# First cross-attention of a six-stage perceiver: ScalarE copies the turned queries of two tiles ago ahead of a tile's logarithm instead of behind its exponential

## The chip, the cores and the metric

The kernel runs on one core of one Trainium2 chip. The metric is the device time of one execution in microseconds, median over several executions; lower is better. Engines are named as in the profile: PE is TensorE, ACT is ScalarE, DVE is VectorE, POOL is GpSimd and SP issues DMAs. Each engine works through its own list of instructions in the order of the program, and waits on semaphores where another engine's result is needed.

## The reference, cut to what matters

The whole network is six residual steps on 64 x 32 tokens of 128 channels; the change touches the first half of the first one only.

```python
def _L0_xattn_ref(Q, K, V, wq, wk, wv, wo, ...):      # HEADS = 16, DIM_HEAD = 64
    Qn = _layernorm(Q, ln1_g, ln1_b)
    Kn = _layernorm(K, ln1_g, ln1_b)
    Vn = _layernorm(V, ln1_g, ln1_b)
    q = _split_heads(Qn @ wq, B, Nq)
    ...
    qn = _l2norm(q)
    kn = _l2norm(k)
    attn = jnp.einsum('bhqd,bhkd->bhqk', qn, kn)      # no softmax
    out = jnp.einsum('bhqk,bhkd->bhqd', attn, v)
    ...
x = x + _L0_xattn_ref(_layernorm(x, axis=-1), ctx_1024, ctx_1024, ...)   # 257 context rows
x = x + _L0_attn_ref(...)        # then five more residual steps
```

## The kernel before, in words

The program is a row of blocks, one behind the other; all engines meet at the end of a block. The first block is the function `q_phase`, the preparation of the first cross-attention; the second is `context_loop`, which runs over the context; all later stages follow.

`q_phase` normalises the 2048 tokens in four parts of 512, and then makes the queries in 16 tiles of 128 tokens. A tile t goes through these steps, and the text calls them by these names:

- **queries(t)** (L2197, PE): the tile times wq, 128 tokens x 1024 columns, into the PSUM tile `q_ps[t % 2]`; it may start when scaling(t - 2) has freed that tile.
- **squares(t)** (L2325, ACT): two squares of 512 columns each, into `sq`.
- **sums(t)** (L2431, DVE): two sums over each head's 64 columns, then a small maximum (L2435).
- **log(t)** and the exponential behind it (L2330 and L2332, ACT): the inverse norms of the 16 heads, two small instructions, in function `rsqrt`.
- **scaling(t)** (L2440, DVE): the queries times the inverse norms, from PSUM into `qs`.
- **turn(t)** (L2212, PE): eight transposes of 128 x 128 into the one PSUM tile `t_ps`. It needs scaling(t), and copy(t - 1), which frees `t_ps`.
- **copy(t)** (L2336, ACT, function `keep`): the turned queries, 1024 columns, from `t_ps` into `qn`.

PE's list is queries(t + 2), turn(t), queries(t + 3), turn(t + 1), and so on. DVE's is sums(t), scaling(t), sums(t + 1). ACT's loop runs over t from 2 to 15 and makes squares(t), log(t) and copy(t - 2) in each round; the last two copies stand behind the loop.

Between the tiles' steps stand single steps of other work: the remaining parts of the normalisation (L2315, L2319, L2418 to L2425), the merged value and output weights (L2204, L2341), and the 257th context row with its own small chain of keys, norms and values (L2371 to L2407 on ACT, L2457 to L2482 on DVE, L2218 to L2240 on PE). Of these the 128 small matmuls of `last_values` (L2240) matter here: on PE they stand behind turn(13), and need ACT's copies L2401, which stand in ACT's round 13. Behind them PE has only turn(14), turn(15) and the scores and outputs of that last context row (L2250, L2259) up to the end of the block.

Of the kernel before, what the change touches and what calls it, by code (L numbers as in the profile page):

```python
# [51 lines left out]
def wait_past(eng, sem, value):  # L52

    if isinstance(value, int) and value <= 0:
        return
    eng.wait_ge(sem, value)
# [2056 lines left out]
def q_phase(nc, sem, x_in, consts, dram, entry, w, vec, q_res, qn, wvo, wk_hi, wk_lo, craw, c_loaded):  # L2113


    with ExitStack() as inner:
# [32 lines left out]
        def of(p):  # L2149
            return slice(p * BANK, (p + 1) * BANK)  # L2150

        def ln_bank(p):
            return (t_ps, m_ps)[p // 2][:, p % 2 * BANK:(p % 2 + 1) * BANK]
# [11 lines left out]
        with nc.Block() as block:  # L2165
            @block.sync
            def _(sp):
                sp.dma_start(consts["all"], entry["consts"]).then_inc(c_in, 16)
                for p in range(parts):
                    sp.dma_start(x_in[:, of(p)], entry["x"][:, of(p)]).then_inc(x_loaded[p], 16)  # L2170
                sp.dma_start(w[:, :], dram["xattn_w"][:, X_FIRST:X_FIRST + X_MLP]).then_inc(w_loaded, 16)
                sp.dma_start(ctl[:, :], dram["ctx"][:, CTX - 1, :]).then_inc(l_loaded, 16)
                for j in range(3):
                    sp.dma_start(craw[:, j, :, :].rearrange("p (b i) d -> p b i d", i=CT),
                                 dram["ctx"][2 * j:2 * j + 2, 0:CT * P, :].rearrange("b (p i) d -> p b i d", i=CT)
                                 ).then_inc(c_loaded[j], 16)
# [119 lines left out]
            @block.scalar  # L2296
            def _(act):
                act.dma_start(w0[:, X_WQ:X_WVT], dram["xattn_w"][:, X_WQ:X_WVT]).then_inc(wq_loaded, 16)
                act.dma_start(w0[:, X_WVT:X_FIRST], dram["xattn_w"][:, X_WVT:X_FIRST]).then_inc(wr_loaded, 16)
                nc.scalar.preload_act_table_set(LOG_EXP)  # L2300

                def square_x(p):
                    act.wait_ge(ln_centred, p + 1)
                    nc.scalar.activation(tmp[:, of(p)], q_res[:, of(p)], ACT.Square).then_inc(ln_squared, 1)

                def log_twice(p):
                    act.wait_ge(ln_var, p + 1)
                    nc.scalar.activation(tmp[:, of(p)], ln_bank(p), ACT.Ln, scale=1.0 + 1e-5, bias=eps10).then_inc(ln_log, 1)

                def log_once(p):  # L2310
                    nc.scalar.activation(r1[:, of(p)], ln_bank(p), ACT.Ln, bias=eps5).then_inc(ln_log, 1)

                def exp_twice(p):
                    act.wait_ge(ln_log, (1, 2, 5, 6)[p])
                    nc.scalar.activation(tmp[:, of(p)], tmp[:, of(p)], ACT.Exp, scale=-0.5).then_inc(r12_done, 1)  # L2315

                def exp_once(p):
                    act.wait_ge(ln_log, LOGS)
                    nc.scalar.activation(r1[:, of(p)], r1[:, of(p)], ACT.Exp, scale=-0.5).then_inc(r1_done, 1)  # L2319

                def square(t):
                    for j in range(2):
                        act.wait_ge(q_ready, 2 * t + j + 1)
                        wait_past(act, ss_ready, 2 * (t - 2) + j + 1)
                        nc.scalar.activation(sq[:, t % 2, j * BANK:(j + 1) * BANK], q_ps[t % 2][:, j * BANK:(j + 1) * BANK],  # L2325
                                             ACT.Square).then_inc(q_squared, 1)

                def rsqrt(t):
                    act.wait_ge(ss_kept, t + 1)
                    nc.scalar.activation(rq[:, t % 2, :], rq[:, t % 2, :], ACT.Ln, scale=NORM_SCALE).then_inc(ss_log, 1)  # L2330
                    act.wait_ge(ss_log, t + 1)
                    nc.scalar.activation(rq[:, t % 2, :], rq[:, t % 2, :], ACT.Exp, scale=-0.5, bias=back8).then_inc(rq_done, 1)  # L2332

                def keep(t):
                    act.wait_ge(q_turned, t + 1)
                    nc.scalar.activation(qn[:, :, t * P:(t + 1) * P], t_ps[:, :].rearrange("p (c t) -> p c t", t=P),  # L2336
                                         ACT.Copy).then_inc(qn_kept, 1)

                def keep_wvo(i):
                    act.wait_ge(wvo_ready, i + 1)  # L2340
                    nc.scalar.activation(wvo[:, i::2, :], m_ps[:, :].rearrange("p (h d) -> p h d", d=D), ACT.Copy).then_inc(wvo_kept, 1)  # L2341

                square_x(0)
                square_x(1)
                log_twice(0)
                exp_twice(0)
                square_x(2)
                log_twice(1)
                square_x(3)
                exp_twice(1)  # L2350
                log_once(0)
                log_once(1)
                log_twice(2)
                square(0)
                log_twice(3)
                log_once(2)
                log_once(3)
                rsqrt(0)
                square(1)
                rsqrt(1)  # L2360
                keep_wvo(0)
                for t in range(2, tiles):
                    square(t)
                    rsqrt(t)
                    keep(t - 2)
                    if t == 2:
                        exp_twice(2)
                        keep_wvo(1)
                    if t == 3:
                        act.wait_ge(l_mv, 1)  # L2370
                        nc.scalar.activation(lrstd[:, :], lmv[:, 1:2], ACT.Ln, bias=eps5[0:B]).then_inc(l_log, 1)  # L2371
                        act.wait_ge(l_log, 1)
                        nc.scalar.activation(lrstd[:, :], lrstd[:, :], ACT.Exp, scale=-0.5).then_inc(l_rstd, 1)
                        exp_twice(3)
                    if t == 5:
                        exp_once(0)
                    if t == 6:
                        act.wait_ge(l_turned, 1)
                        act.wait_ge(l_cleared, 2)
                        nc.scalar.activation(kn_last[:, :], m_ps[:, 0:B], ACT.Copy).then_inc(l_cols, 1)  # L2380
                        nc.scalar.activation(kn_cols[:, :, 16:32], m_ps[:, 0:B].rearrange("p (g b) -> p g b", b=16),
                                             ACT.Copy).then_inc(l_cols, 1)
                    if t == 7:
                        exp_once(1)
                    if t == 8:
                        act.wait_ge(l_keys, 1)
                        nc.scalar.activation(kl[:, :], m_ps[0:B, :], ACT.Square).then_inc(l_squared, 1)
                    if t == 9:
                        act.wait_ge(l_kept, 1)
                        nc.scalar.activation(rl[:, :], rl[:, :], ACT.Ln, scale=NORM_SCALE).then_inc(l_nlog, 1)  # L2390
                        act.wait_ge(l_nlog, 1)
                        nc.scalar.activation(rl[:, :], rl[:, :], ACT.Exp, scale=-0.5, bias=back8[0:B]).then_inc(l_rn, 1)
                    if t == 10:
                        exp_once(2)
                    if t == 11:
                        exp_once(3)
                    if t == 13:
                        act.wait_ge(l_kturned, 1)
                        for j in range(2):
                            r = slice(XDH * j, XDH * (j + 1))  # L2400
                            nc.scalar.activation(k_cols[r, :, :, j, :], m_ps[r, 0:XC * B].rearrange("p (c g b) -> p c g b", g=LGROUPS, b=16),  # L2401
                                                 ACT.Copy).then_inc(l_kcols, 1)
                    if t == 14:
                        nc.scalar.activation(wk_hi[:, :], w0[:, X_WK:X_WK + XH * XDH], ACT.Copy).then_inc(wk_high, 1)
                keep(tiles - 2)
                act.wait_ge(vl_ready, 1)
                nc.scalar.activation(vl[:, :, :], m_ps[:, :].rearrange("p (n d) -> p n d", d=D), ACT.Copy).then_inc(vl_kept, 1)  # L2407
                keep(tiles - 1)
# [1108 lines left out]
```

## Time and profile before

| what | us |
|---|---|
| median of 3 executions | 2696.42 |
| lowest and highest | 2693.63 and 2698.3 |
| span of the profiled execution, first to last instruction | 2695.9 |
| preparation block ends, context loop begins (in that execution) | 110.66 |

The profiled execution has no device time of its own beside its span; its span lies 0.5 us under the median of the three. The preparation is about 4% of the whole time. The page's shares of busy time run over all stages, so they say little of it; the rows below are cut to the block.

### The profile page before, as it was taken

Reading aid. Unit: us, or ns where it says so; the run is one execution under the profiler, and the core shown is the slowest. Engines: PE = TensorE matmul, PEld = TensorE weight load, DVE = VectorE, ACT = ScalarE, POOL = GpSimd, SP = SyncE. Lnnn points to the kernel's source line nnn. Section 1 sums busy time; section 2 is a strip of 40 time slices with the busy share of each in tenths; the row PEclk is TensorE's granted clock in tenths of the full one; section 3 lists DMA queues with packets and bytes.
Section 4 is the critical chain, followed back from the end, with each engine's and each line's share of the span. In section 5 each row is a group of like instructions: output and inputs, shape, how many; then the busy total and the mean of one; then the engine's idle time right before and its main releaser. Section 6 shows DMA issues by size and latency. Waiting matters only on the chain. (4 is left out here: it accounts for less than half of the span.)

```text
span 2695.9 us, 29165 instructions
## 1 busy us (share of the span) xinstructions
PE 2436.8 (90%) x9278; PEld 1363.3 (51%) x9278; DVE 2145.5 (80%) x2841; ACT 1883.0 (70%) x2673; POOL 790.8 (29%) x466
## 2 busy tenths in 40 slices
PE   7799999999889999999999999999966899756998
PEld 3466666665334444444444444444423677454776
DVE  5687777774599999999999999999957888486454
ACT  5465555554588899898889989888856677435444
POOL 0111111110244444444444444444400000000554
PEclk9899999999999999999999999999986899977999
DMA  2000000000100100101010010100000011320211
GB/s 72 13 17 16 16 17 20 17 5 8 79 1 0 40 0 0 40 0 39 0 40 0 0 39 0 40 0 1 0 12 23 24 47 39 88 47 14 80 64 47
DMA packets 40927, 67.74 MB, mean 25 GB/s; under 512 B 15128, under 2 KB 31832, under 8 KB 39640
## 3 DMA queue, kind: packets, MB, share of 16 engines
q1 hardware_dynamic: 40512, 64.13, 7.2%
q10 hardware_dynamic: 288, 2.10, 0.2%
q8 instruction: 58, 0.95, 0.2%
q14 instruction: 69, 0.57, 0.1%
HBM read 60.91 MB, written 5.31 MB: 25 GB/s over the span
## 5 line engine op out<-in xcount | busy, mean ns | idle before, releaser
L251 PE MATMUL a_ps<-a_x,a_w 128*128 128x512 f32 x1536 | 695.4, 597 | 25.7 <-DVE a_kf L599 13.0
L251 PEld LDWEIGHTS a_ps<-a_x,a_w 128*128 128x128 f32 x1536 | 291.5, 191 | 405.0 <-issue 368.0
L774 POOL TENSOR_TENSOR a_den<-a_qf,a_ksum 128x1024 f32<-128x1024 f32 x128 | 271.0, 2117 | 511.1 <-DVE a_qf L592 474.5
L777 POOL TENSOR_TENSOR a_num<-a_qf,a_kvsum 128x1024 f32<-128x1024 f32 x128 | 294.8, 2303 | 186.0 <-DVE a_kvsum L617 185.9
L2690 ACT ACTIVATE x_sqk<-x_b_k 128x512 f32<-128x512 f32 x256 | 152.9, 597 | 156.0 <-PE x_b_k L2602 149.7
L2766 DVE TENSOR_REDUCE x_rn<-x_sqk 128x8 f32<-128x512 f32 x256 | 174.4, 682 | 105.0 <-ACT x_sqk L2690 101.0
L262 PE MATMUL a_ps<-a_att,a_w 128*128 128x512 f32 x480 | 215.8, 592 | 0.0
L592 DVE SCALAR_TENSOR_TENSOR a_qf<-a_eq,a_qf 128x1024 f32<-128x1024 f32 x128 | 195.4, 1526 | 1.7
L2583 POOL TENSOR_TENSOR x_kn<-x_craw,x_w 128x256 f32<-128x256 f32 x64 | 46.9, 733 | 503.0 <-DVE x_craw L2755 481.4
L445 ACT ACTIVATE a_den<-a_den,consts 128x1024 f32<-128x1024 f32 x128 | 147.0, 1148 | 55.2 <-POOL a_den L774 55.2
L599 DVE SCALAR_TENSOR_TENSOR a_kf<-a_ek,a_ps 128x1024 f32<-128x1024 f32 x128 | 155.6, 1215 | 28.5 <-ACT a_ps L441 23.8
L611 DVE SCALAR_TENSOR_TENSOR a_ek<-a_ps,a_w,a_kf 128x1024 f32<-128x1024 f32 x128 | 163.2, 1275 | 10.7 <-PE a_ps L251 10.6
L440 ACT ACTIVATE a_ek<-a_ps,a_w 128x1024 f32<-128x1024 f32 x128 | 142.2, 1111 | 37.9 <-PE a_ps L251 31.8
L2602 PE MATMUL x_b_k<-x_wk_hi,x_kt_hi 128*128 128x512 f32 x256 | 159.8, 624 | 4.7 <-DVE x_kt_lo L2761 4.7
L624 DVE SCALAR_TENSOR_TENSOR a_att<-a_num,a_den 128x1024 f32<-128x1024 f32 x128 | 155.7, 1216 | 5.3 <-ACT a_den L447 4.3
L433 ACT ACTIVATE a_eq<-a_ps,a_w 128x1024 f32<-128x1024 f32 x128 | 142.0, 1110 | 23.5 <-PE a_ps L251 15.1
L605 DVE TENSOR_REDUCE a_ksum<-a_kf 128x32 f32<-128x1024 f32 x128 | 155.2, 1212 | 1.1
L617 DVE TENSOR_REDUCE a_kvsum<-a_ek 128x32 f32<-128x1024 f32 x128 | 155.2, 1212 | 0.5
L1437 POOL TENSOR_TENSOR m_hid_lo<-m_hid,m_hid_hi 128x1024 fp32r<-128x1024 f32 (+1 forms) x43 | 102.6, 2397 | 175.8 <-ACT m_hid_hi L1393 175.8
L262 PEld LDWEIGHTS a_ps<-a_att,a_w 128*128 128x128 f32 x480 | 91.2, 190 | 114.8 <-issue 114.8
L434 ACT ACTIVATE a_qf<-a_ps,a_w 128x1024 f32<-128x1024 f32 x128 | 142.3, 1112 | 0.0
L2616 PE MATMUL x_b_y<-x_sc,x_kn 128*128 128x512 f32 x256 | 139.9, 630 | 0.5 <-DVE x_sc L2776 0.5
(423 smaller groups left out, 5211.1 us busy)
## 6 DMA issues: line engine op xcount, KB each, us to landing
a_w<-layers SPq DMA_DIRECT2D x8, 2577.0 KB, 9.2
x_craw<-ctx SPq DMA_DIRECT2D x32, 256.0 KB, 2.7
y_cx<-ctx_t SPq DMA_DIRECT2D x16, 512.0 KB, 3.7
m_wb<-m_scratch SPq DMA_DIRECT2D x16, 512.0 KB, 3.8
n_w<-experts SPq DMA_DIRECT2D x8, 544.0 KB, 5.0
x_w<-xattn_w ACTq DMA_DIRECT2D x1, 1536.0 KB, 9.4
x_all<-x_t SPq DMA_DIRECT2D x4, 256.0 KB, 9.4
t_scratch<-t_q_t SPq DMA_DIRECT2D x4, 256.0 KB, 3.5
```

The costliest lines, as they stand in the source:

```text
L251: last = nc.tensor.matmul(bank(tile, j), col(par, part * HK + u * P, P), x[:, t0:t0 + BANK], start=True, stop=True)
L262: last = nc.tensor.matmul(bank(tile_t, j), col(par, C_WO + c * D, D), bank(att[:, half, c, :], j), start=(c == 0), stop=(c == CH - 1))
L592: nc.vector.scalar_tensor_tensor(out=qf[:, b, :], in0=eq[:, b, :], scalar=1.0, in1=qf[:, b, :], op0=ALU.add, op1=ALU.add).then_inc(q_feat, 1)
L599: nc.vector.scalar_tensor_tensor(out=kf[:, b, :], in0=ek[:, b, :], scalar=1.0, in1=tile_k[:, :], op0=ALU.min, op1=ALU.add).then_inc(k_feat, 1)
L605: nc.vector.tensor_reduce(ksum[:, b, :], by_batch(kf[:, b, :]), AX_X, ALU.add).then_inc(k_summed, 1)
L611: nc.vector.scalar_tensor_tensor(out=ek[:, b, :], in0=tile_v[:, :], scalar=bias(par, C_BV + u), in1=kf[:, b, :], op0=ALU.add, op1=ALU.mult ...
L617: nc.vector.tensor_reduce(kvsum[:, b, :], by_batch(ek[:, b, :]), AX_X, ALU.add).then_inc(kv_summed, 1)
L624: nc.vector.scalar_tensor_tensor(out=att[:, half, c, :], in0=num[:, b, :], scalar=1.0, in1=den[:, b, :], op0=ALU.mult, op1=ALU.mult).then_ ...
L774: nc.gpsimd.tensor_tensor(by_batch(den[:, b, :]), by_batch(qf[:, b, :]), bcast(ksum[:, b, :], S), ALU.mult).then_inc(d_ready, 1)
L777: nc.gpsimd.tensor_tensor(by_batch(num[:, b, :]), by_batch(qf[:, b, :]), bcast(kvsum[:, b, :], S), ALU.mult).then_inc(n_ready, 1)
L2602: last = nc.tensor.matmul(b_k[n % 2][:, :], a[:, b % 4, t], k[:, f], start=(p == 0), stop=(p == 2))
L2766: nc.vector.tensor_reduce(rn[:, b % 4, 8 * c:8 * c + 8], sqk[:, n % 2, :].rearrange("p (h d) -> p h d", d=XDH), AX_X, ALU.add).then_inc(n_ ...
```

## The change

In ACT's loop, `keep(t - 2)` moves up by one place, from behind `rsqrt(t)` to ahead of it. No instruction is added or removed, no other engine's list is touched, and no DMA stands in the moved step.

```diff
                 for t in range(2, tiles):
                     square(t)
+                    keep(t - 2)
                     rsqrt(t)
-                    keep(t - 2)
                     if t == 2:
                         exp_twice(2)
                         keep_wvo(1)
```

ACT's list at the loop's first two rounds, before. Here `x_pa0` and `x_pa1` are `q_ps`, `x_pa2` is `t_ps`, and `x_pa3` is a fourth PSUM tile:

```order
L2325 ACTIVATE x_sq<-x_pa0 128x512 x2
L2330 ACTIVATE x_rq<-x_rq 128x16
L2332 ACTIVATE x_rq<-x_rq,consts 128x16
L2336 ACTIVATE x_qn<-x_pa2 128x8x128
L2315 ACTIVATE x_tmp<-x_tmp 128x512
L2341 ACTIVATE x_wvo<-x_pa3 128x8x128
L2325 ACTIVATE x_sq<-x_pa1 128x512 x2
L2330 ACTIVATE x_rq<-x_rq 128x16
L2332 ACTIVATE x_rq<-x_rq,consts 128x16
L2336 ACTIVATE x_qn<-x_pa2 128x8x128
```

The same place with the change:

```order
L2325 ACTIVATE x_sq<-x_pa0 128x512 x2
L2336 ACTIVATE x_qn<-x_pa2 128x8x128
L2330 ACTIVATE x_rq<-x_rq 128x16
L2332 ACTIVATE x_rq<-x_rq,consts 128x16
L2315 ACTIVATE x_tmp<-x_tmp 128x512
L2341 ACTIVATE x_wvo<-x_pa3 128x8x128
L2325 ACTIVATE x_sq<-x_pa1 128x512 x2
L2336 ACTIVATE x_qn<-x_pa2 128x8x128
L2330 ACTIVATE x_rq<-x_rq 128x16
L2332 ACTIVATE x_rq<-x_rq,consts 128x16
```

The copy L2336 now stands right behind the two squares, and the logarithm L2330 behind the copy.

ACT's list at rounds 13 and 14, before, with the copies L2401 that `last_values` needs:

```order
L2325 ACTIVATE x_sq<-x_pa1 128x512 x2
L2330 ACTIVATE x_rq<-x_rq 128x16
L2332 ACTIVATE x_rq<-x_rq,consts 128x16
L2336 ACTIVATE x_qn<-x_pa2 128x8x128
L2401 ACTIVATE x_k_cols<-x_pa3 64x32x16 x2
L2325 ACTIVATE x_sq<-x_pa0 128x512 x2
L2330 ACTIVATE x_rq<-x_rq 128x16
L2332 ACTIVATE x_rq<-x_rq,consts 128x16
L2336 ACTIVATE x_qn<-x_pa2 128x8x128
L2404 ACTIVATE x_wk_hi<-x_w0 128x1024
```

The same place with the change:

```order
L2325 ACTIVATE x_sq<-x_pa1 128x512 x2
L2336 ACTIVATE x_qn<-x_pa2 128x8x128
L2330 ACTIVATE x_rq<-x_rq 128x16
L2332 ACTIVATE x_rq<-x_rq,consts 128x16
L2401 ACTIVATE x_k_cols<-x_pa3 64x32x16 x2
L2325 ACTIVATE x_sq<-x_pa0 128x512 x2
L2336 ACTIVATE x_qn<-x_pa2 128x8x128
L2330 ACTIVATE x_rq<-x_rq 128x16
L2332 ACTIVATE x_rq<-x_rq,consts 128x16
L2404 ACTIVATE x_wk_hi<-x_w0 128x1024
```

Here copy(12), the last L2336 of the piece, moves from behind log(14) to ahead of it, and copy(11) likewise in the round before; the steps between the rounds keep their places.

## Rows read from the trace of the kernel before

**Rows 1.** The page: its first line, and one group (busy, mean ns of one).

```profile
span 2695.9 us, 29165 instructions
...
L2766 DVE TENSOR_REDUCE x_rn<-x_sqk 128x8 f32<-128x512 f32 x256 | 174.4, 682 | 105.0 <-ACT x_sqk L2690 101.0
```

**Rows 2.** Timeline, end of the block: start us, us, engine, line, operation [idle before].

```profile
110.66 1.28 ACT L2673 ACT_TABLE_LOAD   x1 [12.97 <-PEq L2165]
```

**Rows 3.** Windows, one stretch of the tiles: busy time per engine, granted clock.

```profile
36.00:48.00 12.00, 8.28 (x38) 4.46 (x37) 9.90 (x17) 8.54 (x19) 0.00 (x0) 1.00 0.01 2
```

**Rows 4.** Waits from 26 to 100 us: total us, times, longest.

```profile
DVE x_rq L2431 <- ACT x_sq L2325: 7.4, 10, 1.5
```

**Rows 5.** Timeline, round 14 and PE's turn(13) behind it.

```profile
81.31 1.19 ACT L2401 ACTIVATE x_k_cols<-x_pa 64x512 f32<-64x512 f32 x2
...
82.46 1.88 PE L2197 MATMUL x_pa<-x_w,x_xq 128*128 128x512 f32 x4
82.53 1.09 ACT L2325 ACTIVATE x_sq<-x_pa 128x512 f32<-128x512 f32 x2
...
83.23 1.28 DVE L2431 TENSOR_REDUCE x_rq<-x_sq 128x8 f32<-128x512 f32 x2 [1.47 <-ACT x_sq L2325]
...
84.75 0.22 ACT L2330 ACTIVATE x_rq<-x_rq 128x16 f32<-128x16 f32 x1 [1.14 <-DVE x_rq L2435]
...
85.22 1.00 ACT L2336 ACTIVATE x_qn<-x_pa 128x1024 f32<-128x1024 f32 x1
85.34 1.23 DVE L2440 TENSOR_TENSOR x_qs<-x_pa,x_rq 128x1024 f32<-128x1024 f32 x1 [0.62 <-ACT x_rq L2332]
86.12 1.04 ACT L2404 ACTIVATE x_wk_hi<-x_w 128x1024 fp32r<-128x1024 f32 x1
...
86.36 1.06 PE L2212 MATMUL x_pa<-consts,x_qs 128*128 128x128 f32 x8 [2.02 <-ACT x_qn L2336]
```

**Rows 6.** Timeline, rounds 7 to 12: sums that waited for squares, and their neighbours.

```profile
50.61 1.09 ACT L2325 ACTIVATE x_sq<-x_pa 128x512 f32<-128x512 f32 x2
...
51.74 1.28 DVE L2431 TENSOR_REDUCE x_rq<-x_sq 128x8 f32<-128x512 f32 x2 [0.29 <-ACT x_sq L2325]
...
55.84 1.28 DVE L2431 TENSOR_REDUCE x_rq<-x_sq 128x8 f32<-128x512 f32 x2 [0.76 <-ACT x_sq L2325]
...
60.31 1.28 DVE L2431 TENSOR_REDUCE x_rq<-x_sq 128x8 f32<-128x512 f32 x2 [0.54 <-ACT x_sq L2325]
...
62.42 1.22 DVE L2440 TENSOR_TENSOR x_qs<-x_pa,x_rq 128x1024 f32<-128x1024 f32 x1 [0.62 <-ACT x_rq L2332]
...
63.56 1.20 DVE L2477 TENSOR_REDUCE x_rl<-x_kl 64x16 f32<-64x1024 f32 x1
...
66.13 1.28 DVE L2431 TENSOR_REDUCE x_rq<-x_sq 128x8 f32<-128x512 f32 x2 [1.17 <-ACT x_sq L2325]
...
74.59 1.28 DVE L2431 TENSOR_REDUCE x_rq<-x_sq 128x8 f32<-128x512 f32 x2 [0.16 <-ACT x_sq L2325]
```

**Rows 7.** Timeline, rounds 2 and 3.

```profile
29.10 1.29 PE L2212 MATMUL x_pa<-consts,x_qs 128*128 128x128 f32 x8
...
30.91 0.21 ACT L2330 ACTIVATE x_rq<-x_rq 128x16 f32<-128x16 f32 x1 [0.96 <-DVE x_rq L2435]
...
32.30 1.98 PE L2197 MATMUL x_pa<-x_w,x_xq 128*128 128x512 f32 x4
...
34.12 1.04 PE L2212 MATMUL x_pa<-consts,x_qs 128*128 128x128 f32 x8
...
34.39 1.28 DVE L2431 TENSOR_REDUCE x_rq<-x_sq 128x8 f32<-128x512 f32 x2 [1.27 <-ACT x_sq L2325]
...
35.91 0.22 ACT L2330 ACTIVATE x_rq<-x_rq 128x16 f32<-128x16 f32 x1 [0.99 <-DVE x_rq L2435]
```

**Rows 8.** Windows of PE alone during `last_values`: us, PE busy (instructions), granted clock.

```profile
88.00:89.00 1.00, 1.00 (x26) 0.50 0.00 0
...
91.00:92.00 1.00, 1.00 (x42) 0.98 0.08 16
```

**Rows 9.** Timeline, `last_values` and turn(14).

```profile
87.36 5.37 PE L2240 MATMUL x_pa<-x_wvo,x_kn_cols 128*32 128x128 f32 x128
...
92.66 1.09 PE L2212 MATMUL x_pa<-consts,x_qs 128*128 128x128 f32 x8
```

## The prediction

> **What bounds the kernel now.** The page gives the span, 2695.9 us [rows 1]. Its chain of waits reaches back only into the last stage, so I read the preparation by itself, first the timeline at the block's end: ACT goes on at 110.66 after 12.97 us of nothing to do, released by the meeting of all engines [rows 2]. So whatever the block's last work gains passes whole to everything behind it; nothing else bridges the blocks.
>
> Within the block the windows show no engine full: from 36 to 48 us DVE is busy 9.90 of 12, ACT 8.54, PE 8.28 [rows 3]. The waits say who is late: DVE's sums wait for ACT's squares, 7.4 us in 10 waits [rows 4], and ACT's log waits in turn for DVE's sums, 1.14 in the round shown below [rows 5]. Each tile is thus a circle over ACT and DVE, and the 7.4 are the most that an earlier start of the squares can give back inside the tiles.
>
> One tile is read in full, round 14 [rows 5]. Squares to first sum: 83.23 - 82.53 = 0.70. First sum to log: 1.52. Log to copy: 0.47. Copy to ACT's next instruction: 0.90. Log to scaling: 0.59. Scaling to DVE's next instruction: 63.56 - 62.42 = 1.14 [rows 6]; DVE's next starts 0.08 ahead of the end listed. From these come two rounds. ACT's: 0.70 + 1.52 + 0.47 + 0.90 = 3.59 plus the single steps that stand in ACT's round. DVE's: 1.52 + 0.59 + 1.14 = 3.25 plus its own single steps. The longer sets the pace, and where ACT's does, the sums show a wait.
>
> **The change, part by part.** The copy is 1.00 us long and is neither added nor removed; it goes from one place of ACT's list to another.
>
> *Where it lands.* Behind the squares ACT is idle for 1.14 us until the log's input is there [rows 5]. The copy can start about 1.0 after the squares' start (two squares take 1.09) and lets ACT go 0.90 later, at 1.9; the log is due at 0.70 + 1.52 = 2.22. So the copy costs nothing, with 0.3 to spare, if turn(t - 2) is done by then. It is: turn(t - 2) waits for copy(t - 3), now done 2.0 after squares(t - 1), and for queries(t) ahead of it on PE. Scaling(t - 2) ends 1.82 behind its log and queries take 1.88 [rows 5], so turn(t - 2) starts some 3.8 after log(t - 2), that is 2.8 after squares(t - 1), and ends 1.04 later; a round of 3.25 puts that 0.6 behind the start of squares(t), 0.4 ahead of the copy. Without the cover it would cost 0.90 per tile.
>
> *Where it doesn't fit: rounds 2 and 3.* Turn(0) ends at 30.39, so copy(0) holds log(2) until about 30.42 + 0.90 = 31.32 instead of 30.91. That is lost again without harm, since queries(3) hold the squares of tile 3 until 34.28 anyway. Turn(1) ends at 35.16, and log(3) comes at 35.19 + 0.90 = 36.09 instead of 35.91 [rows 7]. From there on DVE sets the pace and carries this **loss of 0.19**.
>
> *What the tiles gain.* ACT's round falls to 2.69 plus its single steps. DVE then waits only where ACT's single step exceeds DVE's own by over 3.25 - 2.69 = 0.56. I go through the 7.4 us. The waits of rounds 2 and 3 (1.27 in the latter [rows 7]) come from PE and stay; so does that of round 10, 1.17 [rows 6], where ACT waits for DVE's sums of the last context row; that of round 15 lies behind turn(13) and off the path. Rounds 7, 8, 9 and 12 lose theirs: 0.29 + 0.76 + 0.54 + 0.16 = 1.75 [rows 6], and 4 x 0.08, since DVE's next instruction then starts ahead of the listed end: **2.07**. Round 14 waited 1.47 behind copy(11) and L2401, which takes 1.22 (81.31 to 82.53) [rows 5]; the 1.22 stays, the copy's **0.90** goes. Sum at the sums of tile 14: 2.07 + 0.90 - 0.19 = 2.78.
>
> *What turn(13) gains.* From sums(14) to turn(13) were 86.36 - 83.23 = 3.13, with PE idle for 2.02 until copy(12), which stood behind log(14) [rows 5]. Now copy(12) ends 1.0 + 1.00 after squares(14) and turn(13) could start 0.14 later, which is 2.14 - 0.70 = 1.44 behind sums(14). Queries(15) come out the same: scaling(13) ends 1.82 behind log(13), a handover of 0.1 (estimate) and 1.88 make 3.80; sums(14) stand 0.47 + 1.22 + 0.70 = 2.39 behind that log; 1.41. **Gain 3.13 - 1.44 = 1.69.** Behind turn(13) stands `last_values`, and PE works through to the block's end; the other engines' steps there (scaling(15), its copies) were done before PE came to them. So the path gains 2.78 + 1.69 = 4.47. The lower bound takes out round 7: its squares start at 50.61, so the sums were due at 51.31 and DVE was free at 51.45, yet they began at 51.74; the copy did not cause that 0.29, and without its 0.37 the gain is 4.1. I take **4.3**.
>
> *PE's clock.* `last_values` ran partly at the lower level: 26 instructions in a microsecond at a granted 0.50, and 42 at 0.98 [rows 8]. It took 87.36 to 92.66, 5.30 us; all at the upper level it would be 128 / 42 = 3.05 [rows 9]. The clock fell just after PE's idle 2.02. With turn(13) right behind queries(15), that gap becomes some 1 us, between turn(12) and queries(15). If the clock holds, 2.2 are saved, of which I count 2.1; if it falls all the same, or if other executions of before had not lost it there, nothing. The profile is one execution and the three times differ by 4.7, so I take the middle, **1.0**. On this the Trainium skill ("TensorE: Matmul & The Clock Gate", What's actually happening) says that the monitor behind the clock runs on by itself and is not restarted by a kernel, so that the place of a fall differs between runs; no run shown here bears on that. By it the middle would be right, and the sum the same.
>
> *Other prices.* The copy now lies beside the sums instead of the scaling. No row shows these sums beside a copy; the nearest is the same sum in the context loop, where ACT works beside it, at a mean of 682 ns [rows 1]. Two of those, overlapped by 0.08, make 1.28, as here [rows 5], so I take nothing for it. No DMA, no POOL or SP work moves.
>
> **Sum.** 4.3 + 1.0 = 5.3, against the profiled span 2695.9 - 5.3 = 2690.6; the median lies 0.5 above the span: **2691.1**. That is 0.197%, right at the 0.2% (5.4 us) that a measurement of this kernel can about tell from no change.
>
> **Rivals.**
>
> *PE holds the pace* (gain small). Freed rounds of 3.25 leave PE's 1.82 + 1.04 = 2.86 per tile (32.30 to 34.12, and a turn) [rows 7] little room; where the clock falls to half, 5.7 exceeds either round, and before and after run alike. Against it: the granted clock is 1.00 from 36 to 48 us [rows 3]. With a third of the gain left, 1.5: 2694.9.
>
> *The copy holds the log* (slower). If turn(t - 2) ends over 1.3 after squares(t), the log waits behind the copy in every round, not in two. At round 2's price of 0.41 in rounds 3 to 14, 12 x 0.41 = 4.9, and with no wait recovered: 2701.3; with the whole copy exposed, 12 x 0.90 = 10.8. Against it: the 0.7 that my walk leaves. The Trainium skill ("PSUM — Partial Sum Buffer", Engine vs sequencer instructions) says that ScalarE's queue is strictly first in, first out; by that alone the log pays for every copy ahead of it. Before the log ACT is idle anyway [rows 5], which that rule leaves out.
>
> *The whole copy leaves the path* (larger). 12 x 0.90 = 10.8: 2685.6. Against it: DVE waited for squares only 7.4 us in all [rows 4].
>
> **Chances.** My forecast 0.72, with times of its own from 2695.9 - 4.47 - 2.1 + 0.5 = 2689.8 to 2692.3; a little over half of that, 0.40, lies beyond 0.2%. PE's pace 0.16, the slower rival 0.07, the larger 0.05. So faster 0.45, same 0.48, slower 0.07. The range goes from 2688.4, 1.4 of scatter below the forecast's best, to 2694.9, where PE's pace ends.
>
> **What would show it.** The block should end at 106.4, or about 104.3 with the clock held; before the log, ACT's idle should shrink from 1.14 to about 0.3, the copy standing in it; the sums' waits should vanish in rounds 7, 8, 9 and 12 and stay at about 0.6 in round 14; log(3) should come 0.2 late; turn(13) should follow queries(15) without a gap. The prediction is wrong if ACT waits for PE ahead of the copies in most rounds, if DVE still waits for squares in rounds 8 and 9, or if the gain at the block's end is not found in the whole time.

## The result, and the profile after

The changed kernel takes 2692.84 us (median of 20 executions, 2688.05 to 2696.84), the kernel before, run beside it, 2698.13 (20 executions, 2692.25 to 2701.98). The ratio is 0.9981, 95% interval 0.9975 to 0.9988: 5.3 us between the medians, 3.2 to 6.7 by the interval. The interval does not reach down to zero; in size the gain is the 0.2% that the prediction named as about the least that can be told.

The timeline of the changed kernel, for the end of the block ([rows 5, 9, 2] before):

```profile
79.50 1.09 ACT L2325 ACTIVATE x_sq<-x_pa 128x512 f32<-128x512 f32 x2
79.78 1.96 PE L2197 MATMUL x_pa<-x_w,x_xq 128*128 128x512 f32 x4 [1.01 <-DVE x_qs L2440]
80.19 1.28 DVE L2431 TENSOR_REDUCE x_rq<-x_sq 128x8 f32<-128x512 f32 x2 [0.56 <-ACT x_sq L2325]
80.47 1.03 ACT L2336 ACTIVATE x_qn<-x_pa 128x1024 f32<-128x1024 f32 x1
...
81.64 1.06 PE L2212 MATMUL x_pa<-consts,x_qs 128*128 128x128 f32 x8
81.72 0.22 ACT L2330 ACTIVATE x_rq<-x_rq 128x16 f32<-128x16 f32 x1 [0.22 <-DVE x_rq L2435]
...
82.64 3.93 PE L2240 MATMUL x_pa<-x_wvo,x_kn_cols 128*32 128x128 f32 x128
...
86.49 1.09 PE L2212 MATMUL x_pa<-consts,x_qs 128*128 128x128 f32 x8
...
104.49 1.28 ACT L2673 ACT_TABLE_LOAD   x1 [12.97 <-PEq L2165]
```

Copy(12) stands in what was ACT's idle time: of the 1.14 us ahead of the log 0.22 are left, and the log still comes 1.53 behind the sums. Turn(13) follows queries(15) without a gap, 1.45 behind sums(14) instead of 3.13. The block ends at 104.49 instead of 110.66, but this execution also comes to sums(2) 1.36 later (30.29 against 28.93), so the fit with the 104.3 of the forecast is chance. Counted from sums(2) the block is 7.53 shorter here.

The timeline for rounds 2, 3 and 7 to 10 ([rows 6, 7] before):

```profile
30.29 1.28 DVE L2431 TENSOR_REDUCE x_rq<-x_sq 128x8 f32<-128x512 f32 x2 [0.24 <-ACT x_sq L2325]
...
34.39 1.28 DVE L2431 TENSOR_REDUCE x_rq<-x_sq 128x8 f32<-128x512 f32 x2 [0.36 <-ACT x_sq L2325]
...
35.91 0.21 ACT L2330 ACTIVATE x_rq<-x_rq 128x16 f32<-128x16 f32 x1
...
51.34 1.27 DVE L2431 TENSOR_REDUCE x_rq<-x_sq 128x8 f32<-128x512 f32 x2
...
54.59 1.27 DVE L2431 TENSOR_REDUCE x_rq<-x_sq 128x8 f32<-128x512 f32 x2
...
58.43 1.27 DVE L2431 TENSOR_REDUCE x_rq<-x_sq 128x8 f32<-128x512 f32 x2
...
64.25 1.28 DVE L2431 TENSOR_REDUCE x_rq<-x_sq 128x8 f32<-128x512 f32 x2 [1.17 <-ACT x_sq L2325]
```

The waits ahead of sums(7), (8) and (9) are gone, that of round 10 has stayed at 1.17. Round 3 is not as forecast: its wait fell from 1.27 to 0.36, and log(3), forecast 0.2 late, starts 5.62 after sums(2), where it started 35.91 - 28.93 = 6.98 after them in the first profile of before. The waits from 26 to 100 us, in total, number and longest, show who is late now:

```profile
ACT x_rq L2330 <- DVE x_rq L2435: 12.5, 14, 1.7
PE x_pa L2197 <- DVE x_qs L2440: 9.6, 9, 1.7
...
DVE x_rq L2431 <- ACT x_sq L2325: 2.6, 5, 1.2
```

DVE waits 2.6 us for squares instead of 7.4 [rows 4]; what is left lies in rounds 2, 3, 10, 14 and 15, so the wait of round 12 is gone too. PE's queries now wait for DVE's scaling.

All profiles in one table; each number is the difference of two starts in the timeline, in us ("end" is the first instruction of the context loop on ACT):

| profile | sums(2) to sums(3) | sums(3) to sums(14) | sums(14) to turn(13) | turn(13) to turn(14) | turn(14) to end | sums(2) to end |
|---|---|---|---|---|---|---|
| before, first | 5.46 | 48.84 | 3.13 | 6.30 | 18.00 | 81.73 |
| before, second | 5.01 | 48.94 | 3.14 | 4.62 | 18.01 | 79.72 |
| before, third | 5.47 | 48.85 | 3.13 | 6.29 | 18.00 | 81.74 |
| before, fourth | 5.01 | 48.85 | 3.13 | 4.62 | 18.01 | 79.62 |
| changed, first | 4.10 | 45.80 | 1.45 | 4.85 | 18.00 | 74.20 |
| changed, second | 4.10 | 45.82 | 1.45 | 4.62 | 18.00 | 73.99 |
| changed, third | 4.10 | 45.80 | 1.45 | 4.63 | 18.00 | 73.98 |
| tiles_only | 5.22 | 46.24 | 3.13 | 4.63 | 18.00 | 77.22 |
| tail_only | 5.34 | 48.94 | 1.44 | 4.63 | 18.00 | 78.35 |
| head_only | 4.09 | 48.85 | 3.13 | 6.23 | 18.01 | 80.31 |
| q15_twice | 5.30 | 48.97 | 3.14 | 4.62 | 18.00 | 80.03 |
| hold | 8.06 | 79.55 | 2.84 | 4.83 | 18.00 | 113.28 |
| before_fill | 5.00 | 47.13 | 3.14 | 6.23 | 18.01 | 79.51 |
| after_fill | 4.09 | 41.56 | 1.45 | 4.63 | 18.00 | 69.73 |

The four profiles of before end 80.70 after sums(2) in the mean, the three of the changed kernel 74.06: the block gains 6.6 us. Two of the four (first and third) had PE's clock at its lower level in round 2 and at `last_values`; the other two and the three changed ones had it at the upper level in both places. Among those the block gains 79.67 - 74.06 = 5.6 (means of two and of three), so about 1.0 of the 6.6 hangs on which executions happened to be profiled.

Outside the block the executions scatter: from its end to the end of the span they take 2583.5 to 2585.2 before and 2583.5 to 2589.3 changed. The gain of 5.3 in the whole time has 6.6 inside its interval. Over all 14 profiles that stretch takes 2581.0 to 2590.8, and the longest has the old order (before_fill), so a difference of this size comes without the change; that the changed order costs nothing behind the block is not shown.

### The profile page after: what moved, and what is told of

Same layout as the page of the kernel before. It is cut to its first block and busy times, and to the rows that moved or that the text cites. A ratio compares the mean times of both kernels' runs of the same rounds, so it can differ in the third digit from the quotient of the medians.

```text
span 2693.8 us, 29165 instructions
## 1 busy us (share of the span) xinstructions
PE 2436.4 (90%) x9278; PEld 1364.6 (51%) x9278; DVE 2145.0 (80%) x2841; ACT 1884.0 (70%) x2673; POOL 791.2 (29%) x466
```

## The experiments

Behind each name stand the ratio to the kernel before, run beside it, its 95% interval, and the two medians. The edits of tiles_only, tail_only, hold and head_only are shown against the changed kernel.

**tiles_only** (0.9979, 0.9969 to 0.9989; 2690.15 against 2696.71 us).

```diff
-                    keep(t - 2)
+                    if t < 14:
+                        keep(t - 2)
                     rsqrt(t)
+                    if t >= 14:
+                        keep(t - 2)
```

> The copy stands ahead of the logarithm in rounds 2 to 13 and behind the exponential in rounds 14 and 15. Theory (the copy's 0.90 us leaves ACT's round, DVE then sets the pace): sums(14) as early as in the changed kernel, some 2.8 to 3.0 us ahead of before measured from sums(3); turn(13) again 3.1 us behind sums(14) with PE idle for about 2 us ahead of it; block end about 2.8 us earlier than before plus whatever the clock does; time 2.5 to 3.5 us under before. Rival (what the change gains lies in the last two rounds alone): sums(14) where it was, time as before.

Sums(3) to sums(14) takes 46.24, 2.6 to 2.7 less than before and 0.4 short of the changed kernel's 45.80, and turn(13) stands 3.13 behind sums(14) again, so the rounds gain by themselves. The block is 80.70 - 77.22 = 3.5 shorter than before in the mean. The whole time moves by 6.6 between the medians (3.0 to 8.4), more than the 2.5 to 3.5 expected and more than the whole change gave: the medians are too coarse to share out the gain, and the parts rest on the block.

This execution also shows what the prediction had walked through for rounds 2 and 3. In the windows PE's clock is at the lower level there (us, busy time per engine, clock):

```profile
28.00:30.00 2.00, 2.00 (x7) 1.14 (x6) 1.62 (x3) 1.64 (x3) 0.00 (x0) 0.50 0.00 0
```

as it was in the first profile of before, and not in the second (PE alone, first and second):

```profile
26.00:30.00 4.00, 4.00 (x10) 0.57 0.00 0
26.00:30.00 4.00, 4.00 (x23) 1.00 0.00 0
```

The timeline of tiles_only has copy(0) and copy(1) waiting for PE:

```profile
30.63 1.02 ACT L2336 ACTIVATE x_qn<-x_pa 128x1024 f32<-128x1024 f32 x1 [0.70 <-PE x_pa L2212]
...
35.40 1.02 ACT L2336 ACTIVATE x_qn<-x_pa 128x1024 f32<-128x1024 f32 x1 [0.28 <-PE x_pa L2212]
...
36.32 0.21 ACT L2330 ACTIVATE x_rq<-x_rq 128x16 f32<-128x16 f32 x1
...
36.90 1.23 DVE L2443 TENSOR_TENSOR x_qs<-x_pa,x_rq 128x1024 f32<-128x1024 f32 x1 [0.85 <-ACT x_rq L2332]
...
83.73 1.06 PE L2212 MATMUL x_pa<-consts,x_qs 128*128 128x128 f32 x8 [1.59 <-ACT x_qn L2336]
```

Log(3) comes late and scaling(3) waits 0.85 instead of 0.62: the loss that was put at 0.19 is 0.23 here. In the last row PE waits 1.59 for copy(12), where about 2 was expected.

**tail_only** (0.9992, 0.9983 to 1.0001; 2694.14 against 2696.71).

```diff
+                    if t >= 14:
+                        keep(t - 2)
                     rsqrt(t)
-                    keep(t - 2)
+                    if t < 14:
+                        keep(t - 2)
```

> The copy stands ahead of the logarithm in rounds 14 and 15 only. Theory: the tiles up to sums(14) keep the waits of before (7.4 us in 10), turn(13) stands 1.4 us behind sums(14) instead of 3.1, a gain of 1.7; with PE's gap ahead of last_values closed, last_values takes 3.9 us instead of 5.3 where the clock had fallen, so 1.7 to 3.2 us under before. Rival (the rounds of the tiles make the gain): time as before within 0.5 us.

In the timeline turn(13) follows sums(14) after 1.44, while the wait ahead of those sums is the 1.47 of before:

```profile
83.47 1.28 DVE L2434 TENSOR_REDUCE x_rq<-x_sq 128x8 f32<-128x512 f32 x2 [1.47 <-ACT x_sq L2325]
...
84.91 1.06 PE L2212 MATMUL x_pa<-consts,x_qs 128*128 128x128 f32 x8 [0.34 <-ACT x_qn L2336]
```

The 1.7 of the tail is there by itself and adds to the rounds' gain. The sums wait 6.4 us in all, not the 7.4 expected, because the count takes in round 15, where the wait is 0.28 instead of the 1.19 of before. The whole time moves by 2.6 us between the medians, which its interval does not tell from nothing.

**q15_twice** (0.9997, 0.9989 to 1.0006; 2695.75 against 2696.71). On the kernel before:

```diff
                 def queries(t):
                     ...
                     wait_past(pe, q_scaled, t - 1)
+                    if t == tiles - 1:
+                        for j in range(2):
+                            nc.tensor.matmul(q_ps[t % 2][:, j * BANK:(j + 1) * BANK], xq[:, t * P:(t + 1) * P],
+                                             w0[:, X_WQ + j * BANK:X_WQ + (j + 1) * BANK], start=True, stop=True)
                     for j in range(2):
                     ...
```

> The order of before, but PE makes queries(15) twice in a row (the same numbers), which fills the 2 us for which it waited for copy(12). Nothing on the path moves: squares(15) start 2.7 us after queries(15) end in before. Theory on the clock: PE has no gap of 2 us ahead of last_values, the granted clock stays at 1.00 there and last_values takes 3.9 us instead of 5.3; the block ends up to 1.4 us earlier, time 0 to 1.4 us under before, depending on how often before loses the clock there. Rival (the clock's fall there has nothing to do with the gap): last_values 5.3 us as before, time the same or some tenths more.

**before_again**, **before_third**, **before_fourth**: the kernel before, unchanged, for further profiles.

> The kernel before once more, for a second profile. If the place of the clock's fall is the program's, the clock falls again at last_values and it takes 5.3 us; if it differs between executions, it may take 3.9 us here, and the falls in other stages stand elsewhere too. The order of waits in the tiles is the same in either case: sums wait for squares some 7 us in 26 to 100 us.

> The kernel before, a third profile, to count how often the clock falls at last_values: it did in the first (5.4 us), not in the second (3.7 us). If the fall comes by chance of its place, either may come; sums(3) to turn(13) 52.0 us within 0.2 in any case.

> The kernel before, a fourth profile, for the same count: last_values 3.7 or about 5.3 us; sums(3) to turn(13) 52.0 us within 0.2 in any case.

Windows of PE alone (us, busy, clock), the first profile of before:

```profile
87.00:91.00 4.00, 4.00 (x79) 0.58 0.00 0
```

and q15_twice:

```profile
84.00:87.00 3.00, 2.69 (x10) 1.00 0.00 0
87.00:91.00 4.00, 4.00 (x131) 1.00 0.01 4
```

With the gap filled (0.31 is left ahead of turn(13)) the clock held. But it held in the second and fourth profile of before too, where turn(13) to turn(14) is 4.62 with the gap in place, so one profile of q15_twice shows little. Over all profiles but hold, whose clock was low already ahead of turn(13): the kernels with PE's 2.0 us gap ahead of turn(13) (before, head_only, before_fill) lost the clock at `last_values` in 4 of 6 executions; those where the gap is 1.6 or less (changed, tiles_only, tail_only, q15_twice, after_fill) in 0 of 7. So a fall at this place was seen behind the gap of 2.0 alone, and not each time, and the price is 6.30 - 4.62 = 1.68. That the gap causes it is likely by this count, not shown. The timed runs of q15_twice (1.0 under before between the medians) cannot tell its share of that from none.

The other expectations for the kernel before came out: sums(3) to turn(13) took 51.97 to 52.08 in all four profiles, and the sums' waits were 7.1 us in the second.

**after_again**, **after_third**: the changed kernel, for further profiles.

> The changed kernel once more, for a second profile. Theory: the clock is held at last_values again (about 3.9 us), the sums' waits for squares total about 2 to 3 us in 26 to 100 us, sums(3) to turn(13) take the same 47.2 us within 0.3, and the falls of the clock in later stages stand elsewhere than in the first profile. Rival: last_values at 5.3 us, the gain there being chance.

> The changed kernel, a third profile: last_values 3.7 to 3.9 us if the closed gap holds the clock, sums(2) to turn(13) 51.4 us within 0.2 where PE's clock is full in rounds 2 and 3.

Up to turn(13) the block came out so, within 0.03 us of the first profile. From turn(13) to turn(14) both take 0.2 less than the first (4.62 and 4.63 against 4.85). The granted clock was 1.00 there in all three, so this is not the clock's doing; the reason stays open. The falls of the clock in later stages, expected elsewhere, stand in much the same stretches, and differ in whether they come and how long they last: from 280 to 295 us the mean clock is 0.77, 0.77 and 0.89 in the three, from 215 to 232 it is 1.00, 1.00 and 0.80.

**hold** (1.0126, 1.011 to 1.0141; 2730.42 against 2696.9).

```diff
                     square(t)
-                    keep(t - 2)
+                    if t == 2:
+                        keep(0)
+                    if 2 <= t <= 13:
+                        keep(t - 1)
+                    if t == 15:
+                        keep(13)
                     rsqrt(t)
```

> The copy of one tile ago, instead of two, stands between a tile's squares and its logarithm (rounds 3 to 13). Theory: a copy ahead of the log costs nothing only because turn(t - 2) is done by then. Turn(t - 1) ends about 4.84 us after log(t - 1) (scaling 1.82, handover 0.1, queries 1.88, turn 1.04), and the copy's 0.90 follows, so the log's round becomes about 5.8 us instead of a mean of 4.2; turn(13) about 15 to 18 us later, time 12 to 18 us over before. Rival (the copy is hidden wherever it stands, since ACT is idle ahead of the log): within 3 us of the changed kernel.

It cost 33.5 us, twice the forecast. The timeline of one round:

```profile
43.54 3.75 PE L2197 MATMUL x_pa<-x_w,x_xq 128*128 128x512 f32 x4 [2.91 <-DVE x_qs L2445]
...
47.09 1.92 PE L2212 MATMUL x_pa<-consts,x_qs 128*128 128x128 f32 x8
49.04 1.02 ACT L2336 ACTIVATE x_qn<-x_pa 128x1024 f32<-128x1024 f32 x1 [5.00 <-PE x_pa L2212]
49.96 0.21 ACT L2330 ACTIVATE x_rq<-x_rq 128x16 f32<-128x16 f32 x1
```

The copy waits 5.00 us for its turn, and the log stands behind it. PE in turn waits for DVE's scaling, 2.91 us in nine of these rounds, and its clock falls, in this window to a mean of 0.78:

```profile
60.00:90.00 30.00, 20.23 (x55) 9.82 (x54) 13.57 (x22) 11.77 (x26) 0.00 (x0) 0.78 0.00 0
```

Queries take 3.75 in the round shown instead of 1.96. A round then takes 6 to 8 us, and 9.4 in round 10, instead of the 5.8 worked out at the upper level. The slower rival of the prediction is real, one tile further on.

**after_fill** (0.9962, 0.9948 to 0.9975; 2685.56 against 2696.9). DVE's loop, on the changed kernel; `single(t)` holds the steps that stood behind scaling(t):

```diff
                 for t in range(2, tiles):
                     norm(t)
+                    if t - 1 not in (2, 9):
+                        single(t - 1)
                     scale(t)
-                    if t == 2:
                     ...
+                    if t in (2, 9, 15):
+                        single(t)
```

> The changed kernel, and DVE's single steps of rounds 3 to 6, 8 and 10 to 12 moved from behind a tile's scaling into the 0.62 us for which DVE waits for log and exponential of the next tile. Theory (with the copy away DVE sets the pace): about 0.6 us is saved at each of 8 places, 4 to 5 us less what ACT's or PE's rounds then hold back; time 2 to 4.5 us under the changed kernel, 7 to 10 under before. Rival (PE, at 2.86 us of work per tile, holds the pace already): time as the changed kernel's within 1 us, with DVE's waits for squares growing by what was moved.

**before_fill** (0.9996, 0.9987 to 1.0005; 2695.4 against 2696.9): the same edit on the kernel before.

> The same DVE edit on the kernel before. Theory (there ACT's round of 3.59 us plus its single steps holds the pace in most rounds): only rounds 4, 5, 6, 10 and 12, where DVE's round was the longer, give something back, by the differences of the two rounds 0.55 + 0.38 + 0.42 + 0.27 + 0.26 = 1.9 us; the sums' waits for squares grow by 2 to 3 us. Time 1 to 2 us under before, clearly less than the same edit gives the changed kernel. Rival (DVE's work sets the pace in both): the same 4 to 5 us in both.

The timeline of after_fill, round 12:

```profile
70.23 0.17 DVE L2435 TENSOR_SCALAR x_rq<-x_rq 128x16 f32<-128x16 f32 x1
70.31 0.69 DVE L2425 TENSOR_TENSOR x_q_res<-x_q_res,x_s_own 128x512 f32<-128x512 f32 x1
70.44 0.21 ACT L2330 ACTIVATE x_rq<-x_rq 128x16 f32<-128x16 f32 x1 [0.68 <-DVE x_rq L2435]
...
71.02 1.22 DVE L2440 TENSOR_TENSOR x_qs<-x_pa,x_rq 128x1024 f32<-128x1024 f32 x1
...
72.17 1.27 DVE L2431 TENSOR_REDUCE x_rq<-x_sq 128x8 f32<-128x512 f32 x2
```

The step of 0.69 lies in the time for which DVE waited for the log, so scaling(12) shows no wait. The round, sums(12) at 68.93 to sums(13), is 3.24, DVE's bare round, where the changed kernel has 76.30 - 72.46 = 3.84. Sums(3) to sums(14) falls by 4.2 us in the changed kernel (45.80 to 41.56), but by 1.7 in the kernel before (48.84 to 47.13, with 1.9 expected), where DVE's waits for squares grow from 7.4 to 10.3 instead. That is the mark of two kernels with different engines setting the pace. The whole time agrees with it: 11.3 us under before for after_fill (6.7 to 14.0 by the interval, 7 to 10 expected), and 1.5 for before_fill, not told from nothing. After_fill is the fastest kernel here; its block is 74.06 - 69.73 = 4.3 under the changed kernel's, within the 2 to 4.5 expected.

**head_only** (0.9999, 0.9989 to 1.0008; 2696.05 against 2697.09).

```diff
                     square(t)
+                    if t == 2:
+                        keep(t - 2)
                     rsqrt(t)
-                    keep(t - 2)
+                    if t > 2:
+                        keep(t - 2)
```

> The copy stands ahead of the logarithm in round 2 only, every later round as before. The two profiles of the changed kernel have 4.10 us from sums(2) to sums(3) where before has 5.0, against the prediction's walk, in which PE holds that round. Theory now (copy(0) and the step behind it stood on ACT's way to squares(3), PE only where its clock had fallen): sums(2) to sums(3) 4.1 us, the wait ahead of sums(3) 0.36 instead of 1.27, turn(13) 0.9 us earlier counted from sums(2), time 0.9 us under before, which the runs may not tell from none. Rival (PE's queries(3) hold it, and the 0.9 came from elsewhere): sums(2) to sums(3) 5.0 us.

Sums(2) to sums(3) is 4.09, so the 0.9 of round 3 is copy(0)'s; the second profile of before shows the chain (timeline):

```profile
29.53 1.28 DVE L2431 TENSOR_REDUCE x_rq<-x_sq 128x8 f32<-128x512 f32 x2 [0.24 <-ACT x_sq L2325]
...
31.52 1.00 ACT L2336 ACTIVATE x_qn<-x_pa 128x1024 f32<-128x1024 f32 x1
...
32.42 0.62 ACT L2315 ACTIVATE x_tmp<-x_tmp 128x512 f32<-128x512 f32 x1
...
32.94 1.01 ACT L2341 ACTIVATE x_wvo<-x_pa 128x1024 f32<-128x1024 f32 x1
...
33.84 1.08 ACT L2325 ACTIVATE x_sq<-x_pa 128x512 f32<-128x512 f32 x2
```

Copy, the two single steps and the squares stand back to back on ACT: its bare 3.59 and single steps of 0.52 + 0.90 make 5.01, the round that was measured. PE's clock was at the upper level in this round, in head_only too. Counted from sums(2), turn(13) came 56.07 behind instead of 57.0, the 0.9 expected; the whole time moves by 1.0 between the medians, not told from none.

## Why the prediction was right, and where only its sum was

The forecast was 2691.1 against 2692.84 measured, a gain of 5.3 against 5.3 between the medians; the 1.7 between the times is what the three executions shown ahead (median 2696.42) lay under these twenty (2698.13). That the gains agree to a tenth is luck: the block gained 6.6, and the scatter of everything behind it covers the difference. The mechanism held except in rounds 2 and 3, where one term of the path was mis-sized.

- **The copy fits into ACT's idle time.** Right: 0.22 to spare in round 14 against 0.3. PE's turn is done in time; hold shows what happens where it isn't.
- **The tiles gain 2.78.** Mis-sized at its beginning. The recovered waits (2.07 + 0.90 = 2.97) measured 3.0 to 3.1 from sums(3) to sums(14) (48.84 to 48.94 before, 45.80 to 45.82 changed). The step that failed is "the waits of rounds 2 and 3 come from PE and stay", with its loss of 0.19. It was read from one execution, in which PE's clock was at the lower level in round 2 (0.57). With the clock at the upper level, in two of four profiles of before, ACT's own row of steps made the wait, and the copy's 0.9 went as in any other round: 5.01 to 4.10. With it at the lower level the walk was right. There sums(2) to sums(14) takes 54.27 to 54.32 with the old order (before first and third, tail_only, q15_twice) and 51.46 in tiles_only, a gain of 2.8. So with the clock up the path gained 57.0 - 51.35 = 5.6 to 5.7, not 4.3: the 0.9 of round 3 came on top, the loss of 0.19 did not come, and round 7's wait, which the lower bound of 4.1 took out, went as well (sums(6) to sums(7) took 4.21 before and 3.84 changed).
- **Turn(13) gains 1.69.** Right to 0.01: 3.13 to 1.45, and tail_only has it alone.
- **The clock, 1.0 between 0 and 2.1.** The middle was fair: 1.68 in two of four profiles of before, nothing in the others, 0.84 in the mean, and some 0.2 more from round 2 of the same two (5.46 against 5.01). Only the size at the top was off: `last_values` takes 3.63 at the upper level, not the 3.05 worked out from the densest microsecond. A window counts every instruction that it touches, and each of these is listed at 0.27 us while one starts every 0.028, so the 42 were too many. The Trainium skill ("TensorE: Matmul & The Clock Gate", What's actually happening) gives the monitor's running on across kernels as the reason why the point of the clock's change varies between runs; its example is the rise to full speed. What the prediction drew from it for the fall agrees with these profiles: 6.30 and 6.29 from turn(13) to turn(14) in two, 4.62 in two.
- **The sum.** Path and clock together measure 6.6 in the block, and the whole time shows 5.3. The scatter of the rest of the program, up to 5.8 us between single profiles of these two kernels, is larger than the difference.
- **The rivals.** PE did not hold the pace: round 7, which has no single step on DVE, took 54.59 - 51.34 = 3.25, DVE's bare round. The copy did not hold the log, which came 1.53 behind the sums in round 14 against 1.52 before, and ACT waited for PE ahead of two copies only, those behind turn(14) and turn(15). The whole copy did leave ACT's round, but DVE's round took over at once, as after_fill shows.

## What to carry to other kernels

Write the round of each engine as a sum of pitches, with its single steps, and compare them round by round: a step that moves into idle time gives back only the distance to the next engine's round, and the next edit is then on that engine. A wait that the trace puts down to a slow matmul engine should be worked out at both levels of its clock before it is called fixed. And a copy may stand ahead of a wait only as long as what it waits for is surely done: one tile further on, the same move cost 33.5 us.

## What the runs showed of the hardware that was not expected

- Granted clocks differ between executions of one kernel at the same instructions: of four profiles of before, two lost PE's clock in round 2 and at `last_values` (0.57 from 26 to 30 us and 0.58 from 87 to 91 us in the first), two in neither place (1.00).
- PE's gap of 2.0 us ahead of turn(13) and `last_values` was followed by a fall in 4 of 6 executions, gaps up to 1.6 there in 0 of 7.
- A copy that waits for PE can slow PE further: in hold PE idled 2.91 us in nine rounds, and its mean clock from 60 to 90 us was 0.78. By the round worked out at the upper level, 5.8 us, the slower clock makes about half of the 33.5 us lost, an estimate; no run separates the two.
